# Seven tables selected in the first unit and ten in all others, with tables that land where their lower parts go

## The chip, the cores and the metric

The kernel runs on one core of one Trainium2 chip. The metric is the device time of one execution in microseconds. The core has five engines with queues of their own: TensorE (PE; its weight loads are PEld), VectorE (DVE), ScalarE (ACT), GpSimd (POOL) and SyncE (SP), which here only issues transfers.

## The reference

A recommendation model: 26 embedding tables are looked up for 2048 samples, all pairs of the 26 rows and the dense features are multiplied, and a small network follows.

```python
e = jnp.stack([tbl_0[ids[:, 0]], ..., tbl_25[ids[:, 25]]], axis=1)      # 2048 x 26 x 128
sd = jnp.einsum('bfd,bd->bf', e, r_dense_features)
ss = jnp.einsum('bfd,bgd->bfg', e, e)
iu, ju = jnp.triu_indices(26, k=1)
z = jnp.concatenate([r_dense_features, sd, ss[:, iu, ju]], axis=1)
h = jnp.concatenate([z, r_dense_features], axis=1)                      # 607 columns
h = jnp.maximum(h @ W_top1 + b_top1, 0.0)                               # 512
h = jnp.maximum(h @ W_top2 + b_top2, 0.0)                               # 256
y = h @ W_top3                                                          # 2048 x 1
```

Everything is float32. Twelve of the tables have 1000 rows; ten of those are in `CHOICE`.

## The kernel before

The samples are 16 tiles of 128, and two tiles are a unit. An embedding row gets into `eT` (features on partitions, one column per sample and field) in one of two ways.

- **Gathered.** GpSimd issues an indirect DMA for one table and one tile (`rows`, a ring of 29). TensorE transposes the rows in lots of up to four tables (`transpose_lot`, into `turned`), and ScalarE copies a lot into `eT` (`copy_lot`). `PER_UNIT` says how many tables are not gathered, so a tile has 26 minus that many gathers; `lots(T)` cuts them into lots, and `LOT_AT` gives the slots of a step in which lots are transposed (four lots: slots 0, 2, 4, 6; five lots: 0, 2, 3, 5, 6).
- **Selected.** The ten tables of `CHOICE` lie in SBUF, 1024 rows as 8 cells of 128. VectorE makes a one-hot matrix out of the ids (`make_part`, two cells at a time, a ring of 6 parts), TensorE multiplies table by one-hot (`select`), and ScalarE copies the result for both tiles of the unit (`copy_chosen`). A table is split into an upper part in float32r (`upper_part`, a cast by ScalarE) and a lower part, the rest (`lower_part`, a subtraction by VectorE); `select` then takes 16 matmuls per unit. Where a table is not split yet in unit 0 (those not in `SPLIT_FIRST`) the raw float32 table is used instead; the trace shows that as 16 matmuls of longer duration. Number k counts within `CHOICE`.

Before, the raw tables land in rooms that other tiles need later: three in `gram`, six in the half of `eT` that is used from unit 1 on, one in `pairs`. Waits on `table_lo_ready` keep those uses back.

The work runs in steps. The first part (unit 0) selects the tables of unit 0 and transposes tile 0, at the places that `EARLY_LOTS` gives (table number: lot). Then come steps s = 1 to 16 with 8 slots m each. In step s TensorE makes the Gram products of tile s - 1 (`multiply`, two batches in slot 0, two in slot 2), transposes the lots of tile s, selects the tables of the unit (s + 1) // 2, spread evenly over 15 slots of two steps (`cells_before`), and does the layers of an earlier tile (`layer`, `PIECE_AT`). So steps 1 and 2 select unit 1, and steps 13 and 14 select unit 7. Steps 15 and 16 select nothing. The products of a tile go to DRAM (`store`) and come back as pairs on partitions (`bring_back`), both issued by SyncE between its loads of ids (`load_spread`), each of which waits until VectorE has used the ring place. Every engine's order is what the code writes; the engines meet at semaphores.

Of the kernel before, what the change touches and what calls it, by code (L numbers as in the profile page):

```python
# [12 lines left out]
P = 128  # L13
# [18 lines left out]


CHOICE = [25, 24, 23, 22, 20, 18, 13, 12, 7, 6]
PER_UNIT = [9, 10, 10, 10, 10, 9, 9, 9]
NS = len(CHOICE)
SELECTED_ROWS = 1000
CELLS = 8
# [23 lines left out]

SPLIT_FIRST = [1, 3, 5, 7]
SPLIT_ORDER = SPLIT_FIRST + [k for k in range(NS) if k not in SPLIT_FIRST]
GRAM_ROOMS = 3

SLOTS = 8
LOT_AT = {4: [0, 2, 4, 6], 5: [0, 2, 3, 5, 6], 6: [0, 1, 3, 4, 6, 7]}  # L70
# [98 lines left out]
def dlrm_tower(nc, xT_in, ids_rows, ids_cols, tables, W_top1, b_top1, W_top2, b_top2, W_top3, out):  # L169
# [6 lines left out]
    with ExitStack() as ctx:  # L176
# [6 lines left out]
        def sem(name):  # L183
# [5 lines left out]
        row_of = sb("row_of", [P, CELLS])  # L189
        ident = sb("ident", [P, P])  # L190
        table_hi = sb("table_hi", [P, NS, CELLS, P], F32R)
        table_lo = sb("table_lo", [P, NS, CELLS, P], F32R)
        rows = sb("rows", [P, ROWS_RING, P])
        onehot = sb("onehot", [P, PARTS_RING, PART, UNIT], F32R)
# [12 lines left out]
        y_all = sb("y_all", [P, TILES])  # L207

        rooms = [flat[:, k * CELLS * P:(k + 1) * CELLS * P] for flat, count in (
                     (gram[:, :, :, :, :].rearrange("p b i g q -> p (b i g q)"), GRAM_ROOMS),
                     (eT[:, 2:4, :, :, :].rearrange("p t q i f -> p (t q i f)"), 6),
                     (pairs[:, :, :, :].rearrange("p b c s -> p (b c s)"), 1)) for k in range(count)]
        raws = [rooms[SPLIT_ORDER.index(k)] for k in range(NS)]
        w1x = h1T[:, :, :].rearrange("p c s -> p (c s)").rearrange("p (h n) -> p h n", h=2)

        turned = [pb(f"turned{i}", [P, 4, P]) for i in range(2)]
# [52 lines left out]
        def _(sp):  # L272
# [28 lines left out]

            def bring_back(T):
                u = T // 2
                if T == 0:
                    sp.wait_ge(table_lo_ready, NS)
                if T >= 4:
                    sp.wait_ge(layer_ready, PIECES * (T - 4) + L1)
                sp.wait_ge(gram_stored[T % 2], stored(T))
                for f0, fields, width, c, row in LOADS if T < TILES - 1 else LOADS[0::2]:
                    sp.dma_start(pairs[row:row + fields * width, u % 2, c, (T % 2) * P:(T % 2 + 1) * P],  # L310
                                 gram_dram[T][f0 * FIELDS:f0 * FIELDS + max(width, fields * FIELDS), :]
                                 .rearrange("(f w) s -> f w s", f=fields)[:, 0:width])\
                      .then_inc(pairs_in[T % 4], 16)
# [81 lines left out]
        def _(dve):  # L395
# [16 lines left out]

            def lower_part(k):
                dve.wait_ge(table_hi_ready, SPLIT_ORDER.index(k) + 1)
                nc.vector.tensor_tensor(table_lo[:, k, :, :].rearrange("p c d -> p (c d)"),  # L415
                                        raws[k][:, :],
                                        table_hi[:, k, :, :].rearrange("p c d -> p (c d)").bitcast(F32),
                                        ALU.subtract).then_inc(table_lo_ready, 1)
# [27 lines left out]
            for k in range(PER_UNIT[0]):  # L446
                for h in range(TABLE_PARTS):
                    if h == TABLE_PARTS // 2 and k in SPLIT_FIRST:
                        lower_part(k)
                    make_part(0, TABLE_PARTS * k + h)  # L450
            for n, k in enumerate(SPLIT_ORDER[len(SPLIT_FIRST):]):
                lower_part(k)
                for h in range(2 * n, min(2 * n + 2, PARTS_RING)):
                    make_part(1, h)

            for s in range(1, TILES + 1):
                if s == 2:
                    dve.wait_ge(w_in, 16 * WEIGHTS)
                    nc.vector.tensor_tensor(w1d[:, :], w1x[:, 0, :], w1x[:, 1, :], ALU.add).then_inc(w1d_ready, 1)
                for m in range(SLOTS):  # L460
                    for n in batches_at(m):
                        if copier(s - 1, n) == 0:
                            copy_products(s - 1, n)
                    u, w = window_of(s, m)
                    if u < UNITS and 0 < w < WINDOW:
                        for h in range(parts_by(u, w - 1), parts_by(u, w)):
                            make_part(u, h)
                    if u + 1 < UNITS and w == WINDOW:
                        for h in range(PARTS_RING):
                            make_part(u + 1, h)  # L470
                    for job, p in PIECE_AT.get((s, m), []):
                        layer(job, p)
            for p in range(PIECES):
# [3 lines left out]
        def _(act):  # L477
# [19 lines left out]
            def copy_chosen(u, k):  # L497

                i, t = FIRST_SPREAD[u] + k, 2 * u % ET_RING
                if k == 0:  # L500
                    free(2 * u + 1)
                    if u == 1:
                        act.wait_ge(table_lo_ready, PER_UNIT[0])
                act.wait_ge(parts_used, TABLE_PARTS * (i + 1))
                nc.scalar.copy(eT[:, t:t + 2, :, :, FIELDS - 1 - k].rearrange("p t q i -> p t i q"),  # L505
                               chosen_ps[i % 2][:, 0:UNIT].rearrange("p (t i q) -> p t i q", t=2, i=QUAD))\
                  .then_inc(chosen_out, 1)
# [8 lines left out]

            def copy_products(T, m):
                at = T * BATCHES + m
                if T == 0 and m == 0:
                    act.wait_ge(table_lo_ready, GRAM_ROOMS)  # L520
                if m < 2 and T >= 2:
                    act.wait_ge(gram_stored[T % 2], stored(T - 2))
                act.wait_ge(products_ready, at + 1)
                nc.scalar.copy(  # L524
                    gram[0:USED, T % 2, :, :, m * BATCH:(m + 1) * BATCH].rearrange("p i g k -> p k (i g)"),
                    product[m % 2][0:USED, 0:BATCH * PAIR * COLS].rearrange("p (k c) -> p k c", k=BATCH))\
                  .then_inc(products_out[1], 1)
# [20 lines left out]
            for k in range(PER_UNIT[0]):  # L548
                copy_chosen(0, k)
                if k in EARLY_LOTS:  # L550
                    copy_lot(0, EARLY_LOTS[k])
                if k == 6:
                    copy_dense(0)
                for n in {0: [3], 2: [5], 4: [7], 6: [0], 7: [2], 8: [4, 6, 8, 9]}.get(k, []):
                    upper_part(n)

            for s in range(1, TILES + 1):
                for m in range(SLOTS):
                    for n in batches_at(m):
                        if copier(s - 1, n) == 1:  # L560
                            copy_products(s - 1, n)
                    for n in lots_at(s, m):
                        copy_lot(s, n)
                    u, w = window_of(s, m)
                    if u < UNITS and w < WINDOW:
                        for k in range(cells_before(u, w) // CELLS, cells_before(u, w + 1) // CELLS):
                            copy_chosen(u, k)
                    if s % 2 == 1 and m == 1 and u < UNITS:
                        copy_dense(u)
# [139 lines left out]

EARLY_LOTS = {1: 0, 3: 1, 4: 2, 6: 3, 7: 4}


# [24 lines left out]
```

## Time and profile before

| | us |
|---|---|
| median of 3 runs | 363.79 |
| lowest and highest | 362.46, 365.43 |
| the profiled execution, whole | 365.14 |
| its span in the profile | 363.3 |

The page gives the busy share of the span: PE 346.6 us (95%), PEld 333.5 (92%), DVE 235.0 (65%), ACT 152.4 (42%), POOL 254.2 (70%). A PE matmul's end is modelled and matmuls overlap, so its busy share says little of how much room is left; the start-to-start distance of its instructions says more. GpSimd's 70% counts the gathers themselves (960 ns each, 264 of them) and not the 0.3 us between two of them. Times inside the kernel are counted from the start of the span.

### The profile page before, as it was taken

The numbers are of one execution on the slowest core, as the hardware profiler recorded it, in microseconds if no ns is written. First come the engines' busy times: TensorE is split into PE (matmuls) and PEld (weight loads), VectorE is DVE, ScalarE is ACT, GpSimd is POOL, SyncE is SP. The second block draws the span as 40 slices with busy tenths as digits, with TensorE's granted clock in tenths as the row PEclk, the third lists the DMA queues.
The fourth block names the chain that finished last, engine by engine and source line by source line (L and its number), as shares of the span: only waits on it lengthen the run. The fifth ranks groups of instructions, "written<-read, shape, count | busy, mean of one in ns | idle before, by whom it ended". The sixth has DMA issues, their size and how long they took to land.

```text
span 363.3 us, 10643 instructions
## 1 busy us (share of the span) xinstructions
PE 346.6 (95%) x4380; PEld 333.5 (92%) x4380; DVE 235.0 (65%) x738; ACT 152.4 (42%) x225; POOL 254.2 (70%) x271
## 2 busy tenths in 40 slices
PE   4999989999999999999999999999999999998876
PEld 3899888999999999999999999999999999997765
DVE  4799998666846867666756657566855767732212
ACT  1355764444353534444353544444263533342300
POOL 6777777777777777777777777777777777777000
PEclk9999999999999999999999999999999999999999
DMA  6997966565545554654645554455535553424130
GB/s 191 304 274 224 264 140 146 108 116 112 114 105 112 124 118 107 121 108 109 121 104 112 129 115 122 105 111 114 129 90 105 119 115 99 92 72 98 30 61 1
DMA packets 76443, 44.87 MB, mean 124 GB/s; under 512 B 53277, under 2 KB 70285, under 8 KB 76396
## 3 DMA queue, kind: packets, MB, share of 16 engines
q1 hardware_dynamic: 66302, 26.60, 32.5%
q0 software_dynamic: 8448, 17.32, 19.8%
q8 instruction: 35, 0.57, 0.6%
q10 hardware_dynamic: 1646, 0.29, 0.5%
q14 instruction: 12, 0.10, 0.1%
HBM read 38.41 MB, written 5.76 MB: 122 GB/s over the span
## 4 chain that ended last, share of the span: by engine, by line
PE 75%; DVE 8%; DMA 7%; POOL 3%; SPq 3%; issue 2%; ACT 1%; POOLq 0%; ACTq 0%
PE chosen_ps L596 16%; PE chosen_ps L598 16%; PE product L627 13%; PE layer_ps L661 11%; PE turned L609 7%; PE layer_ps L667 7%; DVE onehot L409 5%; PE layer_ps L635 3%; POOL rows L388 3%; DMA gram<-in_tbl 3%; DVE table_lo L415 2%; DMA pairs<-gram_dram 2%; PE layer_ps L672 1%; SPq L299 1%; DMA gram_dram<-gram 1%
## 5 line engine op out<-in xcount | busy, mean ns | idle before, releaser
L388 POOL DMA_INDIRECT rows<-in_tbl,ids x264 | 253.4, 960 | 81.4 <-issue 75.0
L409 DVE TENSOR_SCALAR onehot<-ids_spread,row_of 128x256 fp32r<-128x256 int32 x608 | 189.2, 380 | 4.3 <-DMA ids_spread<-in_ids_rows 4.3
L596 PE MATMUL chosen_ps<-onehot,table_hi 128*128 128x256 f32 x568 | 149.8, 299 | 1.2 <-DVE onehot L409 1.2
L598 PE MATMUL chosen_ps<-onehot,table_lo 128*128 128x256 f32 x568 | 140.4, 282 | 0.0
L596 PEld LDWEIGHTS chosen_ps<-onehot,table_hi 128*128 128x128 f32 x568 | 107.6, 190 | 2.2 <-DVE onehot L409 1.7
L598 PEld LDWEIGHTS chosen_ps<-onehot,table_lo 128*128 128x128 f32 x568 | 108.2, 191 | 0.1
L505 ACT COPY eT<-chosen_ps 128x256 f32<-128x256 f32 x76 | 48.6, 640 | 75.8 <-PE chosen_ps L598 64.3
L493 ACT COPY eT<-turned 128x512 f32<-128x512 f32 (+1 forms) x72 | 48.3, 671 | 55.6 <-PE turned L609 54.2
L524 ACT COPY gram<-product 118x416 f32<-118x416 f32 x58 | 50.0, 923 | 46.8 <-PE product L627 46.8
L438 DVE TENSOR_SCALAR h1T<-layer_ps,b 128x128 f32<-128x128 f32 x62 | 21.7, 350 | 58.5 <-PE layer_ps L661 58.5
L627 PE MATMUL product<-eT 128*54 128x52 f32 x2048 | 57.9, 214 | 1.5 <-issue 0.8
L627 PEld LDWEIGHTS product<-eT 128*54 128x54 f32 x2048 | 53.9, 130 | 5.8 <-issue 1.1
L661 PE MATMUL layer_ps<-pairs,w1p 117*128 117x128 f32 x372 | 51.6, 275 | 0.2 <-DMA pairs<-gram_dram 0.2
L661 PEld LDWEIGHTS layer_ps<-pairs,w1p 117*128 117x128 f32 x372 | 46.3, 191 | 0.4 <-DMA pairs<-gram_dram 0.4
L609 PE MATMUL turned<-ident,rows 128*128 128x128 f32 x264 | 42.6, 280 | 2.6 <-DMA rows<-in_tbl,ids 2.6
L609 PEld LDWEIGHTS turned<-ident,rows 128*128 128x128 f32 x264 | 29.7, 141 | 5.5 <-DMA rows<-in_tbl,ids 3.6
L667 PE MATMUL layer_ps<-h1T,w 128*128 128x128 f32 x256 | 33.4, 275 | 1.1 <-DVE h1T L438 1.1
L667 PEld LDWEIGHTS layer_ps<-h1T,w 128*128 128x128 f32 x256 | 31.1, 192 | 1.4 <-DVE h1T L438 1.4
L441 DVE TENSOR_SCALAR h2T<-layer_ps,b 128x128 f32<-128x128 f32 x32 | 11.2, 350 | 31.2 <-PE layer_ps L667 31.2
L635 PE MATMUL layer_ps<-xT,w1d 128*128 128x128 f32 x124 | 24.2, 276 | 0.0
L593 PE MATMUL chosen_ps<-onehot,eT 128*128 128x256 f32 x80 | 20.6, 416 | 3.1 <-DMA eT<-in_tbl 3.1
L593 PEld LDWEIGHTS chosen_ps<-onehot,eT 128*128 128x128 f32 x80 | 16.5, 212 | 6.0 <-DMA eT<-in_tbl 3.5
(31 smaller groups left out, 88.9 us busy)
## 6 DMA issues: line engine op xcount, KB each, us to landing
ids_spread<-in_ids_rows SPq DMA_DIRECT2D x76, 128.0 KB
gram_dram<-gram SPq DMA_DIRECT2D x62, 87.8 KB
rows<-in_tbl,ids POOLq DMA_INDIRECT x264, 2.9
eT<-in_tbl SPq DMA_DIRECT2D x6, 512.0 KB, 7.2
pairs<-gram_dram SPq DMA_DIRECT2D x31, 58.5 KB
gram<-in_tbl SPq DMA_DIRECT2D x3, 512.0 KB, 7.7
xT<-in_xT SPq DMA_DIRECT2D x8, 128.0 KB
w1p<-in_W_top SPq DMA_DIRECT2D x1, 702.0 KB
```

Of the source, the lines that this page charges most:

```text
L388: nc.gpsimd.indirect_dma_start(out=rows[:, at % ROWS_RING, :], out_offset=None, in_=tables[TABLE_OF[f]], in_offset=bass.IndirectOffsetOnAx ...
L409: made = nc.vector.tensor_scalar(onehot[:, at % PARTS_RING, j, :], ids_spread[:, i % IDS_RING, :], row_of[:, c:c + 1], None, ALU.is_equal)
L493: nc.scalar.copy(eT[:, T % ET_RING, :, :, f0:f0 + k].rearrange("p q i f -> p i q f"), turned[L % 2][:, 0:k, :].rearrange("p f (i q) -> p i ...
L505: nc.scalar.copy(eT[:, t:t + 2, :, :, FIELDS - 1 - k].rearrange("p t q i -> p t i q"), chosen_ps[i % 2][:, 0:UNIT].rearrange("p (t i q) -> ...
L524: nc.scalar.copy(gram[0:USED, T % 2, :, :, m * BATCH:(m + 1) * BATCH].rearrange("p i g k -> p k (i g)"), product[m % 2][0:USED, 0:BATCH * ...
L593: last = nc.tensor.matmul(chosen_ps[i % 2][:, 0:UNIT], raws[k][:, c * P:(c + 1) * P], hot.bitcast(F32), start=(c == 0), stop=(c == CELLS - 1))
L596: nc.tensor.matmul(chosen_ps[i % 2][:, 0:UNIT], table_hi[:, k, c, :], hot, start=(c == 0), stop=False)
L598: last = nc.tensor.matmul(chosen_ps[i % 2][:, 0:UNIT], table_lo[:, k, c, :], hot, start=False, stop=(c == CELLS - 1))
L609: last = nc.tensor.transpose(turned[L % 2][:, k, :], rows[:, (FIRST_ROW[T] + f - 1) % ROWS_RING, :], ident[:, :])
L627: last = nc.tensor.matmul(product[m % 2][half * HALF:half * HALF + PAIR * FIELDS, k * PAIR * COLS:(k + 1) * PAIR * COLS], eT[:, T % ET_RIN ...
L661: last = nc.tensor.matmul(bank[:, 0:P], w1p[0:PC, c, p * P:(p + 1) * P], pairs[0:PC, u % 2, c, first:first + P], start=False, stop=(c == C ...
L667: last = nc.tensor.matmul(bank[:, 0:P], w2[:, c, (p - L1) * P:(p - L1 + 1) * P], h1T[:, c, first:first + P], start=(c == 0), stop=(c == L1 ...
```

## The change

`PER_UNIT` goes from 9, 10, 10, 10, 10, 9, 9, 9 to 7, 10, 10, 10, 10, 10, 10, 10. Tiles 0 and 1 gather 19 rows instead of 17, tiles 10 to 15 gather 16 instead of 17: 262 gathers instead of 264. Selected tables go from 76 to 77. Raw tables land in `table_raw`, which shares its memory with `table_lo`, so the subtraction overwrites the raw table in place; the rooms in `gram`, `eT` and `pairs` and the three waits for them are gone. A lower part of a table that unit 0 uses raw now waits until TensorE has used it. Tables 7, 8 and 9 are cast in slots 1, 3, 5 of step 1 and subtracted in slots 2, 4, 6. `SPLIT_FIRST` loses table 7, and the early lots move to other tables.

```diff
-PER_UNIT = [9, 10, 10, 10, 10, 9, 9, 9]
+PER_UNIT = [7, 10, 10, 10, 10, 10, 10, 10]
...
-SPLIT_FIRST = [1, 3, 5, 7]
+SPLIT_FIRST = [1, 3, 5]
 SPLIT_ORDER = SPLIT_FIRST + [k for k in range(NS) if k not in SPLIT_FIRST]
-GRAM_ROOMS = 3
+
+SPLIT_LATE = {7: (1, 2), 8: (3, 4), 9: (5, 6)}
...
         table_hi = sb("table_hi", [P, NS, CELLS, P], F32R)
+
+        with nc.sbuf_tensor("table_raw", [P, NS, CELLS, P], F32) as table_raw:
+            pass
         table_lo = sb("table_lo", [P, NS, CELLS, P], F32R)
...
-        rooms = [flat[:, k * CELLS * P:(k + 1) * CELLS * P] for flat, count in (
-                     (gram[:, :, :, :, :].rearrange("p b i g q -> p (b i g q)"), GRAM_ROOMS),
-                     (eT[:, 2:4, :, :, :].rearrange("p t q i f -> p (t q i f)"), 6),
-                     (pairs[:, :, :, :].rearrange("p b c s -> p (b c s)"), 1)) for k in range(count)]
-        raws = [rooms[SPLIT_ORDER.index(k)] for k in range(NS)]
+        raws = [table_raw[:, k, :, :].rearrange("p c d -> p (c d)") for k in range(NS)]
...
             def bring_back(T):
                 u = T // 2
-                if T == 0:
-                    sp.wait_ge(table_lo_ready, NS)
...
             def lower_part(k):
                 dve.wait_ge(table_hi_ready, SPLIT_ORDER.index(k) + 1)
+                if k not in SPLIT_FIRST and k < PER_UNIT[0]:
+
+                    dve.wait_ge(parts_used, TABLE_PARTS * (k + 1))
...
-            for n, k in enumerate(SPLIT_ORDER[len(SPLIT_FIRST):]):
+            for n, k in enumerate(SPLIT_ORDER[len(SPLIT_FIRST):PER_UNIT[0]]):
                 lower_part(k)
...
+                    if s == 1:
+                        for k, (_, lower) in SPLIT_LATE.items():
+                            if lower == m:
+                                lower_part(k)
...
                 if k == 0:
                     free(2 * u + 1)
-                    if u == 1:
-                        act.wait_ge(table_lo_ready, PER_UNIT[0])
...
-                if T == 0 and m == 0:
-                    act.wait_ge(table_lo_ready, GRAM_ROOMS)
...
-                for n in {0: [3], 2: [5], 4: [7], 6: [0], 7: [2], 8: [4, 6, 8, 9]}.get(k, []):
+                for n in {0: [3], 2: [5], 4: [0], 5: [2], 6: [4, 6]}.get(k, []):
                     upper_part(n)
...
+                    if s == 1:
+                        for k, (upper, _) in SPLIT_LATE.items():
+                            if upper == m:
+                                upper_part(k)
...
-EARLY_LOTS = {1: 0, 3: 1, 4: 2, 6: 3, 7: 4}
+EARLY_LOTS = {1: 0, 2: 1, 4: 2, 5: 3, 6: 4}
```

What moves, at three places. First TensorE at the end of the first part, before (table 8, used raw, ahead of the products of tile 0; the last lot of tile 0 is one row):

```order
L609 MATMUL turned0<-ident,rows 128x128
L593 MATMUL chosen_ps0<-onehot,eT 128x256 x8
L627 MATMUL product0<-eT 54x52 x16
L627 MATMUL product1<-eT 54x52 x16
L609 MATMUL turned1<-ident,rows 128x128 x4
```

and after (table 6 is the last one):

```order
L612 MATMUL turned1<-ident,rows 128x128 x4
L596 MATMUL chosen_ps0<-onehot,table_raw 128x256 x8
L612 MATMUL turned0<-ident,rows 128x128 x3
L630 MATMUL product0<-eT 54x52 x16
L630 MATMUL product1<-eT 54x52 x16
L612 MATMUL turned1<-ident,rows 128x128 x4
```

The products of tile 0 come two tables earlier, and a lot of three rows stands right ahead of them.

Second, VectorE from the end of the first part into step 1, before:

```order
L409 TENSOR_SCALAR onehot<-ids_spread,row_of 128x256 x16
L415 TENSOR_TENSOR table_lo<-eT,table_hi 128x1024
L409 TENSOR_SCALAR onehot<-ids_spread,row_of 128x256 x12
L415 TENSOR_TENSOR table_lo<-eT,table_hi 128x1024
...
L415 TENSOR_TENSOR table_lo<-eT,table_hi 128x1024 x2
L415 TENSOR_TENSOR table_lo<-pairs,table_hi 128x1024
L409 TENSOR_SCALAR onehot<-ids_spread,row_of 128x256 x36
L459 TENSOR_TENSOR w1d<-h1T 128x512
```

and after:

```order
L405 TENSOR_SCALAR onehot<-ids_spread,row_of 128x256 x4
L414 TENSOR_TENSOR table_lo<-table_raw,table_hi 128x1024
L405 TENSOR_SCALAR onehot<-ids_spread,row_of 128x256 x10
L414 TENSOR_TENSOR table_lo<-table_raw,table_hi 128x1024
L405 TENSOR_SCALAR onehot<-ids_spread,row_of 128x256 x10
L414 TENSOR_TENSOR table_lo<-table_raw,table_hi 128x1024
L405 TENSOR_SCALAR onehot<-ids_spread,row_of 128x256 x12
L414 TENSOR_TENSOR table_lo<-table_raw,table_hi 128x1024
```

Three lower parts that stood together ahead of step 1 now stand between the one-hots of step 1.

Third, TensorE in step 15, slots 2 to 4, before (the third lot of tile 15 ahead of the second layer of tile 13):

```order
L661 MATMUL layer_ps0<-pairs,w1p 128x128 x3
L609 MATMUL turned1<-ident,rows 128x128 x4
L667 MATMUL layer_ps1<-h1T,w2 128x128 x4
L667 MATMUL layer_ps0<-h1T,w2 128x128 x4
L672 MATMUL layer_ps1<-w3,h2T 128x1 x2
```

and after:

```order
L664 MATMUL layer_ps0<-pairs,w1p 128x128 x3
L670 MATMUL layer_ps1<-h1T,w2 128x128 x4
L670 MATMUL layer_ps0<-h1T,w2 128x128 x4
L612 MATMUL turned0<-ident,rows 128x128 x4
L675 MATMUL layer_ps1<-w3,h2T 128x1 x2
```

The third lot moves behind the second layer; the fourth is then the last, and the fifth, of one row, is gone.

## Rows read from the trace of the kernel before

**Rows 1.** Busy time by stretch (length, then each engine's busy time and count; clock, DMA share, GB/s).

```profile
76.61:118.38 41.77, 41.77 (x555) 41.05 (x556) 27.91 (x94) 18.35 (x27) 31.71 (x34) 1.00 0.54 111
...
201.91:241.87 39.96, 39.96 (x540) 39.23 (x541) 25.75 (x86) 17.98 (x27) 30.19 (x33) 1.00 0.51 114
241.87:281.92 40.05, 40.05 (x540) 39.33 (x542) 26.07 (x86) 18.31 (x28) 30.29 (x33) 1.00 0.52 111
281.92:321.90 39.98, 39.98 (x538) 39.26 (x538) 27.21 (x88) 16.98 (x26) 30.22 (x33) 1.00 0.48 106
321.90:338.95 17.05, 14.14 (x210) 12.70 (x210) 4.51 (x11) 4.85 (x7) 11.20 (x12) 1.00 0.36 80
```

**Rows 2.** The chain that ended last, around 338 us (start, length, what).

```profile
335.51 2.59 DMA rows<-in_tbl,ids
...
338.14 0.34 PE turned L609
...
338.95 1.03 PE product L627 x32
```

**Rows 3.** Time line of GpSimd (start, length, instruction, idle before it and its releaser).

```profile
6.67 0.94 POOL L388 DMA_INDIRECT rows<-in_tbl,ids  x1 [0.30 <-issue]
...
51.02 0.94 POOL L388 DMA_INDIRECT rows<-in_tbl,ids  x1 [0.30 <-issue]
...
53.51 0.94 POOL L388 DMA_INDIRECT rows<-in_tbl,ids  x1 [0.30 <-PE turned L609]
```

**Rows 4.** Time line of TensorE and ScalarE in step 15.

```profile
331.80 0.66 PE L609 MATMUL turned<-ident,rows 128*128 128x128 f32 x4 [1.16 <-DMA rows<-in_tbl,ids]
...
334.78 0.58 PE L672 MATMUL layer_ps<-w,h2T 128*128 128x1 f32 x4 [0.54 <-DVE h2T L441]
...
338.14 0.33 PE L609 MATMUL turned<-ident,rows 128*128 128x128 f32 x1 [0.74 <-DMA rows<-in_tbl,ids]
...
337.44 0.67 ACT L493 COPY eT<-turned 128x512 f32<-128x512 f32 x1 [4.28 <-PE turned L609]
```

**Rows 5.** The chain around 310 us: four transposes, one select matmul.

```profile
312.64 0.44 PE turned L609 x4
313.08 0.12 PE chosen_ps L596
```

**Rows 6.** Time line of TensorE up to the start of step 2.

```profile
6.65 6.12 PE L593 MATMUL chosen_ps<-onehot,eT 128*128 128x256 f32 x16 [3.06 <-DMA eT<-in_tbl]
...
15.33 0.66 PE L609 MATMUL turned<-ident,rows 128*128 128x128 f32 x4 [0.66 <-DMA rows<-in_tbl,ids]
...
33.47 3.62 PE L593 MATMUL chosen_ps<-onehot,eT 128*128 128x256 f32 x16
37.86 1.81 PE L627 MATMUL product<-eT 128*54 128x52 f32 x64 [0.77 <-issue]
...
52.97 0.27 PE L609 MATMUL turned<-ident,rows 128*128 128x128 f32 x1
56.14 1.81 PE L627 MATMUL product<-eT 128*54 128x52 f32 x64
57.88 0.66 PE L609 MATMUL turned<-ident,rows 128*128 128x128 f32 x4
```

**Rows 7.** Instructions of GpSimd from 0 to 51.97 us, by line.

```profile
L388 POOL DMA_INDIRECT rows<-in_tbl,ids x38 | 37.9, 998 | 12.5 <-issue 11.3 <-DMA ids<-in_ids_cols 1.2
```

**Rows 8.** Busy time by stretch again; the last but one column is the DMA share.

```profile
6.00:16.00 10.00, 8.70 (x37) 7.38 (x38) 8.73 (x27) 1.70 (x2) 7.56 (x9) 1.00 0.94 295
51.00:57.00 6.00, 6.00 (x73) 5.49 (x74) 6.00 (x21) 2.54 (x5) 4.72 (x5) 1.00 0.65 112
```

**Rows 9.** The page's DMA issues: queue, operation, count, median us to landing.

```profile
rows<-in_tbl,ids POOLq DMA_INDIRECT x264, 2.9
```

**Rows 10.** Who waited for whom, 38 to 56.1 us (us in total, times, longest).

```profile
PE chosen_ps L596 <- DVE onehot L409: 1.2, 1, 1.2
```

**Rows 11.** Time line of VectorE in step 1.

```profile
45.95 11.37 DVE L409 TENSOR_SCALAR onehot<-ids_spread,row_of 128x256 fp32r<-128x256 int32 x36
```

## The prediction

> **What bounds the kernel now.** I read the table by stretches first, cut where TensorE starts the Gram products of a step, then the chain of work that ended last, then GpSimd's gathers, then the time line of TensorE at the two ends of the kernel. In the stretches [rows 1] the column to see is TensorE's busy time against the length of the stretch: 41.77 us of 41.77, 39.96 of 39.96, 40.05 of 40.05. From step 3 to the end of step 14 TensorE never waits; a pair of steps costs what its instructions cost. A pair that selects ten tables takes 41.77 us (steps 5 to 8 read the same), one that selects nine takes 39.96 to 40.05. The chain at the end [rows 2] tells of a second bound: before the last tile's Gram products at 338.95 stands GpSimd, with its last gather issued at 335.51 and landed 2.59 us later. GpSimd issues a gather every 1.25 us (51.02, then 53.51 two gathers later), and nothing holds it up: the gap of 0.30 us is the same whether the profile names TensorE or nothing [rows 3]. So the kernel is balanced: TensorE is full in the middle, and in step 15 it waits 1.16 and 0.74 us for gathered rows [rows 4]. Whichever of the two gets more work sets the end.
>
> **Part 1: three more tables selected late, six gathers fewer.** Units 5, 6 and 7 go from nine tables to ten. They are selected in steps 9 to 14, the three stretches of 39.96, 40.05 and 39.98 us [rows 1], together 119.99. After the change each of these pairs holds what the pair at 76.61 holds, 41.77 us. That is 3 x 41.77 - 119.99 = +5.3 us. By instructions it is the same: 16 select matmuls at 0.12 us are 1.9 us, less two transposes at 0.44/4 = 0.11 us [rows 5], gives 1.7 us for each of three units. All of it lies on the full engine, none beside it. The six gathers saved (7.5 us of GpSimd) lie on the engine that is then no longer the last. **+5.3 us.**
>
> **Part 2: unit 0 selects seven tables, tiles 0 and 1 gather 19 rows each.** Before, TensorE starts its first Gram products at 37.86 [rows 6]. Without tables 7 and 8 (the last one is 33.47 to 37.09) it could start up to 5.7 us earlier; the gather of row 19 and the copies behind it leave perhaps 3.4 of that, some 34.5. But in step 1 it has to transpose all of tile 1 by slot 6, and tile 1 now ends with gather 38 and not 34. Gather 38 is issued at 51.02 [rows 3, 7], in the kernel after as in the kernel before, since nothing holds GpSimd. Before, TensorE took the last lot of tile 1 at 52.97 [rows 6]; 3.4 us earlier is 49.6, and there it now has to stand until the row has landed. How long a gather takes to land has two ends in the trace. The short one is 2.59 us [rows 2]. The long one is some 8.6 us: the fourth gather was issued at 6.67 [rows 3] and TensorE waited for its lot until 15.33 [rows 6], while the tables were loading and the DMA engines were 0.94 busy [rows 8]. The median is 2.9 [rows 9]. From 51 to 57 us the share is 0.65 [rows 8], nearer to the 0.54 of the middle [rows 1] than to that load; I take 3.5, landed at 54.5. Behind the lot in TensorE's queue stand the selects of slots 6 and 7: before, 52.97 to 56.14 is 3.17 us with one transpose, with three it is 3.4. Step 2 starts at 57.9 instead of 56.14, +1.8 us. The first lot of step 2 then needs gather 42, four gathers later at 56.0; at 3.5 us it is there at 59.5, and TensorE asks at 57.9 + 1.74 = 59.6 (two product batches take 57.88 - 56.14). It is that close, so I add 0.5 for it. With both landings at 2.6 us the term is 53.6 + 3.4 - 56.14 = +0.9; with 6 us for one of them it is +4.3; 8.6 us I leave out, since no table loads stand there any more. The whole gain of the shorter first part is spent on this wait. **+2.3 us (0.9 to 4.3).**
>
> After that no further wait follows: 16 gathers take 20.0 us, and a step takes 20.9 on average, so GpSimd draws ahead again.
>
> The Trainium skill (DMA: Bandwidth & Descriptors, "Issuing engines are not separate DMA queues") says that transfers started by different engines end up on the same 16 DMA engines and interleave. By that rule the store and the return of tile 0's products, which SyncE issues a few microseconds earlier than before, fall upon gather 38 itself, and the sum goes to the upper bound of this term, 371.4; by the row of the median it stays at its lower half. No row of before shows gather 38 under that load.
>
> **Part 3: step 15.** Tile 15 now has 16 rows in four lots. TensorE comes some 7.6 us later and GpSimd's last row 2.5 us earlier, so the waits of 1.16 and 0.74 us go [rows 4]. The lot of four that ScalarE copies from 337.44 becomes the last one: 1.16 earlier that is 336.3, plus its 0.67 us of copying and 0.04 to the first product gives 337.0, against 338.95. The wait of 0.54 us for h2T at 334.78 [rows 4] is covered by a lot that moves behind the second layer, but the second layer then waits as long for h1T, which the wait for rows had hidden. **-2.0 us** (-1.4 if both waits stand, -2.5 if neither). From there to the end, 24.35 us, nothing changes.
>
> **Part 4: the splits.** Ten casts and ten lower parts before, as many after; they move. Tables 0, 2, 4 and 6 are split right behind unit 0, tables 7, 8 and 9 in step 1 between the one-hots. That costs nothing as long as VectorE has the one-hots ready. Before, VectorE made TensorE wait 1.2 us in step 1 [rows 10]. Now 16 one-hots stand ahead of step 1 no more, 5.1 us by the pace of 36 in 11.37 us [rows 11]; the last one-hot of step 1 is then made near 52 us, when TensorE still waits for gather 38. The cover is that wait; without it the cost would be 1 to 2 us, but then the term of part 2 shrinks by as much. That table loads wait for nothing now, and that the return of tile 0 no longer waits for the splits, gains nothing, since in neither kernel does TensorE wait long for those pairs. **0.**
>
> **Sum.** 363.30 + 5.3 + 2.3 - 2.0 = 368.9 us of span; with the 1.84 us that lie around the span 370.7, against 365.14 for the profiled execution. The median of the runs is 363.79, 1.35 below it; the same 5.6 us on the median give **369.4 us**.
>
> **Rivals.**
> Gathers still set the end (faster). If TensorE did the extra selects in time that it does not use, the end would follow GpSimd: 262 gathers for 264, 2.5 us less, 361.3. For it speaks the chain of before, which ends in gathers; against it the stretches without any idle time. It decides if TensorE reaches step 15 before about 321.4; by the sum it comes there at 321.90 + 7.6 = 329.5. The median of before alone scatters from 362.46 to 365.43, so this rival and a lucky median share 7 in 100.
>
> The start keeps a little (within 1%). Landings at their shortest and both small waits of step 15 gone give 363.79 + 0.9 + 5.3 - 2.5 = 367.5, and the scatter of the medians can put that under 1%, which is about what a measurement of this kernel can tell from no change. 18 in 100.
>
> The clock falls in the waits (slower still). TensorE stands still in step 1 for about 3 us at slot 5 and 2 us at slot 6. The granted clock is 1.00 in every stretch of before, but no wait so long lies in them. The price can be read from the first table: after a wait of 3.06 us its 16 matmuls took 6.12 us, and the same 16 took 3.62 later [rows 6]. A table or two at that pace is 2 to 4 us, 371.4 to 373.4. 10 in 100. The Trainium skill (TensorE: Matmul & The Clock Gate, part 1) says that the array drops from 2.4 to 1.2 GHz after a stretch without work; by that rule the time would be near 372.
>
> VectorE is late (slower still). The lower parts of tables 4 and 6 wait for ScalarE, which now casts them behind the dense copy and the last lot of tile 0. If that takes 1 to 2 us more than I count, one-hots and not gathers end the waits of step 1: 370.4 to 371.4. 10 in 100.
>
> **How the numbers follow.** The forecast has 55 in 100. The bounds of the terms give 367.5 and 363.79 + 4.3 + 5.3 - 1.4 = 372.0; to hold 8 in 10 the range goes from 366.0 (the scatter of both medians) to 372.4. Faster by over 1% (under 360.2): 0.07. Within 1%: 0.18. Slower by over 1% (over 367.4): 0.55 + 0.10 + 0.10 = 0.75.
>
> **What the profile after would show.** Part 1: the pairs of steps 9 to 14 at 41.77 us, TensorE full. Part 2: first Gram products near 34.5; two waits for gathered rows in step 1, of microseconds each; step 2 starting between 57 and 60. Part 3: no wait for rows in step 15, and the last gather issued near 333.0. Part 4: no long wait for one-hots. The prediction is wrong if step 2 starts before 56, if the late pairs stay near 40 us, or if a wait appears that I place nowhere.

## The result: 1.8% slower

The changed kernel takes 370.39 us (median of 4 runs, 368.12 to 372.99), the kernel before 364.09 us (4 runs, 362.46 to 365.43). The ratio is 1.018 (95% interval 1.0135 to 1.0222), +6.3 us by the medians. 369.4 was forecast, with a range of 366.0 to 372.4. The profiled execution took 372.99 us, the slowest of the four; its span is 371.2, where the other three have 368.5, 368.6 and 366.2. The trace is of the execution that lost most.

The stretches of the kernel after, cut as in [rows 1], columns the same:

```profile
61.70:81.67 19.97, 19.97 (x269) 19.62 (x269) 10.93 (x37) 9.17 (x14) 15.09 (x17) 1.00 0.46 102
81.67:123.44 41.77, 41.77 (x554) 41.05 (x553) 28.07 (x94) 18.52 (x27) 31.41 (x35) 1.00 0.48 112
...
206.97:248.74 41.77, 41.77 (x554) 41.05 (x553) 27.91 (x94) 18.33 (x27) 31.71 (x34) 1.00 0.51 115
248.74:290.50 41.76, 41.76 (x553) 41.04 (x552) 27.56 (x94) 18.36 (x27) 31.70 (x34) 1.00 0.54 111
290.50:332.27 41.77, 41.77 (x553) 41.05 (x553) 29.09 (x96) 17.21 (x25) 31.71 (x34) 1.00 0.47 107
332.27:347.29 15.02, 13.64 (x209) 12.64 (x208) 4.51 (x11) 4.45 (x6) 2.04 (x3) 1.00 0.22 40
347.29:371.20 23.91, 18.03 (x236) 16.45 (x236) 6.30 (x16) 1.76 (x2) 0.00 (x0) 1.00 0.17 32
```

Read against [rows 1]: the three late pairs are 41.77, 41.76 and 41.77 us instead of 39.96, 40.05 and 39.98, +5.3. The stretch from step 15 to the last products is 15.02 instead of 17.05, -2.0. Steps 3 to 8 are the same to 0.01 us. Two stretches of the kernel before that [rows 1] leave out:

```profile
56.14:76.61 20.47, 20.29 (x271) 19.75 (x272) 13.05 (x42) 9.14 (x14) 15.59 (x17) 1.00 0.56 127
338.95:363.30 24.35, 18.04 (x236) 16.46 (x236) 6.32 (x16) 1.79 (x2) 0.00 (x0) 1.00 0.15 26
```

Against these the tail is 0.4 us shorter and step 2 0.5 us. What is left is the start: step 2 begins at 61.70, not at 56.14 [rows 6]. The time line of TensorE up to there, columns as in [rows 6]:

```profile
29.22 0.66 PE L612 MATMUL turned<-ident,rows 128*128 128x128 f32 x4 [0.95 <-DMA rows<-in_tbl,ids]
29.71 3.62 PE L596 MATMUL chosen_ps<-onehot,table_raw 128*128 128x256 f32 x16
33.17 0.49 PE L612 MATMUL turned<-ident,rows 128*128 128x128 f32 x3
35.03 1.81 PE L630 MATMUL product<-eT 128*54 128x52 f32 x64 [1.37 <-ACT eT L514]
39.10 0.66 PE L612 MATMUL turned<-ident,rows 128*128 128x128 f32 x4 [2.26 <-DMA rows<-in_tbl,ids]
...
50.84 0.66 PE L612 MATMUL turned<-ident,rows 128*128 128x128 f32 x4 [0.61 <-DMA rows<-in_tbl,ids]
...
57.50 0.90 PE L612 MATMUL turned<-ident,rows 128*128 128x128 f32 x3 [4.59 <-DMA rows<-in_tbl,ids]
61.70 1.81 PE L630 MATMUL product<-eT 128*54 128x52 f32 x64
```

The first products come 2.8 us earlier than before, and then TensorE stands three times for gathered rows of tile 1. The last wait is 4.59 us, for gather 38 (the 38th gather that GpSimd issues, the last of tile 1). Behind it the last lot and the 20 selects take until 61.70. The chain shows how long that gather was under way, 5.54 us (start, length, what):

```profile
31.62 7.43 DMA rows<-in_tbl,ids
...
51.91 5.54 DMA rows<-in_tbl,ids
57.50 0.90 PE turned L612 x3
58.40 0.21 PE chosen_ps L599
```

The last row holds something else: a select matmul took 0.21 us where [rows 5] has 0.12. The granted clock (last but two column) fell twice between the first products and step 2:

```profile
12.73:40.03 27.30, 22.30 (x191) 19.86 (x190) 24.34 (x62) 15.00 (x22) 20.90 (x22) 1.00 0.99 310
40.03:43.45 3.42, 3.42 (x18) 3.38 (x16) 2.49 (x8) 1.93 (x4) 2.50 (x4) 0.50 0.47 142
43.45:57.10 13.65, 8.86 (x122) 8.28 (x120) 11.03 (x28) 7.67 (x12) 10.60 (x11) 1.00 0.58 105
57.10:60.52 3.42, 3.02 (x14) 3.02 (x15) 0.99 (x4) 0.56 (x1) 2.75 (x3) 0.50 0.45 134
```

Both stretches at 0.50, that is 1.2 GHz, follow waits of TensorE: 1.37 and 2.26 us ahead of the first, 4.59 us ahead of the second. In the kernel before, the clock held at 1.00 from 12 us to the end.

At the other end, TensorE no longer waits for rows, and GpSimd issues its last gather 12 us before TensorE takes the row (345.94). The first four rows answer to [rows 4], the last to [rows 2, 3]:

```profile
341.55 2.02 PE L670 MATMUL layer_ps<-h1T,w 128*128 128x128 f32 x16 [0.54 <-DVE h1T L437]
343.41 0.60 PE L612 MATMUL turned<-ident,rows 128*128 128x128 f32 x4
345.94 0.60 PE L612 MATMUL turned<-ident,rows 128*128 128x128 f32 x4
347.29 1.81 PE L630 MATMUL product<-eT 128*54 128x52 f32 x64 [0.75 <-ACT eT L496]
...
333.98 0.94 POOL L384 DMA_INDIRECT rows<-in_tbl,ids  x1 [0.30 <-issue]
```

### The profile page after: what moved, and what is told of

Same layout as the page of the kernel before. It is cut to its first block, busy times and chain, and to the rows that moved or that the text cites. A ratio compares the mean times of both kernels' runs of the same rounds, so it can differ in the third digit from the quotient of the medians.

```text
span 371.2 us, 10669 instructions
## 1 busy us (share of the span) xinstructions
PE 348.7 (94%) x4394; PEld 336.7 (91%) x4394; DVE 235.7 (64%) x746; ACT 152.5 (41%) x220; POOL 253.3 (68%) x269
## 4 chain that ended last, share of the span: by engine, by line
PE 84%; POOL 7%; DMA 5%; issue 3%; DVE 1%; ACT 0%; ACTq 0%
PE chosen_ps L599 18%; PE chosen_ps L601 18%; PE product L630 14%; PE layer_ps L664 11%; PE turned L612 8%; PE layer_ps L670 8%; POOL rows L384 7%; PE layer_ps L638 4%; DMA rows<-in_tbl,ids 3%; PE layer_ps L675 2%; DMA pairs<-gram_dram 1%; DMA ids<-in_ids_cols 0%; PE chosen_ps L664 0%; DVE h1T L437 0%; ACT gram L523 0%
## 5 line engine op out<-in xcount | busy, mean ns | idle before, releaser
L599 PE MATMUL chosen_ps<-onehot,table_hi 128*128 128x256 f32 x584 | 154.8, 300 | 0.0
L601 PE MATMUL chosen_ps<-onehot,table_lo 128*128 128x256 f32 x584 | 146.1, 285 | 0.0
L601 PEld LDWEIGHTS chosen_ps<-onehot,table_lo 128*128 128x128 f32 x584 | 113.4, 194 | 0.0
L599 PEld LDWEIGHTS chosen_ps<-onehot,table_hi 128*128 128x128 f32 x584 | 112.7, 193 | 0.0
L496 ACT COPY eT<-turned 128x512 f32<-128x512 f32 (+1 forms) x66 | 46.0, 697 | 50.4 <-PE turned L612 49.8
L630 PE MATMUL product<-eT 128*54 128x52 f32 x2048 | 57.9, 215 | 2.3 <-ACT eT L514 1.4
L596 PE MATMUL chosen_ps<-onehot,table_raw 128*128 128x256 f32 x64 | 17.4, 434 | 3.4 <-DMA table_raw<-in_tbl 3.4
L638 PEld LDWEIGHTS layer_ps<-xT,w1d 128*128 128x128 f32 x124 | 19.3, 192 | 0.2
## 6 DMA issues: line engine op xcount, KB each, us to landing
pairs<-gram_dram SPq DMA_DIRECT2D x31, 58.5 KB
```

Source lines behind the costliest of these rows:

```text
L496: nc.scalar.copy(eT[:, T % ET_RING, :, :, f0:f0 + k].rearrange("p q i f -> p i q f"), turned[L % 2][:, 0:k, :].rearrange("p f (i q) -> p i ...
L599: nc.tensor.matmul(chosen_ps[i % 2][:, 0:UNIT], table_hi[:, k, c, :], hot, start=(c == 0), stop=False)
L601: last = nc.tensor.matmul(chosen_ps[i % 2][:, 0:UNIT], table_lo[:, k, c, :], hot, start=False, stop=(c == CELLS - 1))
L630: last = nc.tensor.matmul(product[m % 2][half * HALF:half * HALF + PAIR * FIELDS, k * PAIR * COLS:(k + 1) * PAIR * COLS], eT[:, T % ET_RIN ...
L638: nc.tensor.matmul(bank_of(job, p)[:, 0:P], w1d[:, p * P:(p + 1) * P], xT[:, job // 2 % X_RING, job % 2 * P:job % 2 * P + P], start=True, ...
```

## The experiments

The theory to test: TensorE sets the end; the late tables cost 5.3 us less 2.0, and the rest is lost in step 1, where the lots of tile 1 wait for gathers and selects queue behind them. The rivals: the gathers still set the end; the new split costs something; the fallen clock does; the cause lies outside step 1.

### The parts one by one

**late_three.** The kernel before with the late tables alone.

```diff
-PER_UNIT = [9, 10, 10, 10, 10, 9, 9, 9]
+PER_UNIT = [9, 10, 10, 10, 10, 10, 10, 10]
```

> The kernel before with three more selected tables late (units 5 to 7 take ten), nothing else. If TensorE sets the end once it has more work: the pairs of steps 9 to 14 take 41.8 us each (+5.3 us), the waits for rows in step 15 go (-2.0 us), together +3.3 us, ratio 1.009. If nothing of the late tables were absorbed: +5.3 us, 1.015. If the gathers set the end: 258 gathers instead of 264, -7.5 us, 0.98.

Measured: 1.0123 (1.0088 to 1.0159), 367.40 us against 363.46. The stretches of steps 9 to 14 and of step 15:

```profile
202.38:244.14 41.76, 41.76 (x553) 41.03 (x552) 27.56 (x94) 18.36 (x27) 31.68 (x34) 1.00 0.52 115
244.14:285.91 41.77, 41.77 (x554) 41.04 (x553) 27.92 (x94) 18.35 (x27) 31.70 (x34) 1.00 0.52 113
285.91:327.68 41.77, 41.77 (x554) 41.05 (x553) 29.20 (x96) 17.20 (x25) 31.70 (x34) 1.00 0.46 106
327.68:342.71 15.03, 13.63 (x210) 12.64 (x209) 4.51 (x11) 4.46 (x6) 0.18 (x1) 1.00 0.19 31
```

Both stretches are as in the sum, and the gathers, 7.5 us fewer, bring nothing. The medians differ by 3.9 us where 3.3 was expected, which is at the lower end of the interval. This part is about two thirds of the loss; the intervals of 1.012 and 1.018 overlap, so the share is not sharp.

**seven_only.** The changed kernel with nine tables late.

```diff
-PER_UNIT = [7, 10, 10, 10, 10, 10, 10, 10]
+PER_UNIT = [7, 10, 10, 10, 10, 9, 9, 9]
```

> The changed kernel with nine tables again in units 5 to 7, so only the first part is shorter; 268 gathers. If both bounds hold as I say: TensorE starts step 2 about 2 to 5 us late, but in step 15 it waits for rows again, since the last gather is issued 5.0 us later than in the kernel before (near 340.5); +5.0 us, ratio 1.014. If only TensorE counted: +2 to +5 less what step 15 gives, about 1.005 to 1.01, with no wait for rows in step 15. If the shorter first part were a gain: under 1.0.

Measured: 1.0149 (1.0121 to 1.0177), 369.05 us. Step 2 starts at 58.75, and now TensorE waits for rows twice more, in step 13 and in step 15, with the last gather issued at 340.47 as counted:

```profile
300.68 0.65 PE L612 MATMUL turned<-ident,rows 128*128 128x128 f32 x4 [1.65 <-DMA rows<-in_tbl,ids]
...
336.87 0.66 PE L612 MATMUL turned<-ident,rows 128*128 128x128 f32 x4 [2.08 <-DMA rows<-in_tbl,ids]
...
340.47 0.95 POOL L384 DMA_INDIRECT rows<-in_tbl,ids  x1 [0.31 <-issue]
```

The two parts don't add: 1.012 and 1.015 alone, 1.018 together. Seven tables in unit 0 give GpSimd four more gathers, and the late tables are what takes them off it again. Each part alone puts too much on one of the two engines.

**in_place_nine.** Split in place, no waits for rooms, but nine tables first and nine late.

```diff
-PER_UNIT = [7, 10, 10, 10, 10, 10, 10, 10]
+PER_UNIT = [9, 10, 10, 10, 10, 9, 9, 9]
-SPLIT_FIRST = [1, 3, 5]
+SPLIT_FIRST = [1, 3, 5, 7]
-SPLIT_LATE = {7: (1, 2), 8: (3, 4), 9: (5, 6)}
+SPLIT_LATE = {9: (1, 2)}
-                for n in {0: [3], 2: [5], 4: [0], 5: [2], 6: [4, 6]}.get(k, []):
+                for n in {0: [3], 2: [5], 4: [7], 6: [0], 7: [2], 8: [4, 6, 8]}.get(k, []):
-EARLY_LOTS = {1: 0, 2: 1, 4: 2, 5: 3, 6: 4}
+EARLY_LOTS = {1: 0, 3: 1, 4: 2, 6: 3, 7: 4}
```

> Tables split in place and the waits for the rooms gone, but nine tables in unit 0 and nine late, as before; only table 9 is split in step 1. If the way the tables are split costs nothing: ratio 1.000 within 0.4%, step 2 starting near 56 us. If the split in place, or the moved casts, cost something of their own: 1.004 or more, with TensorE waiting for one-hots in step 1.

Measured: 0.9978 (0.9951 to 1.0004), step 2 at 56.27. Splitting in place, without the waits for rooms, costs nothing that can be told here; the loss comes with `PER_UNIT`. This kernel splits only table 9 in step 1, not 7 and 8 as well. For those two the trace of the changed kernel must do: between 30 and 62 us TensorE waits for no one-hot.

### The start

All kernels in this table but the first have seven tables in unit 0. It has what their traces show: when gather 38 was issued and how long until it landed, when TensorE started steps 2 and 4 (first product), and the ratio.

| kernel | gather 38 | step 2 | step 4 | ratio (interval) |
|---|---|---|---|---|
| before | no lot of tile 1 needs it | 56.1 | 97.9 | |
| changed | 51.91 + 5.54 | 61.7 | 103.0 | 1.018 (1.0135 to 1.0222) |
| seven_only | 50.65 + 3.88 | 58.8 | 100.1 | 1.015 |
| lots_behind | 50.52 + 6.66 | 58.4 | 101.3 | 1.020 (1.0166 to 1.0237) |
| warm | 51.38 + 5.11 | 59.4 | 102.3 | 1.018 (1.0153 to 1.0203) |
| return_later | 51.85 + 3.06 | 57.8 | 101.3 | 1.0175 (1.0127 to 1.0222) |
| all_three | 51.54 + 5.70 | 58.5 | 101.2 | 1.014 (1.0097 to 1.0182) |
| ids_later | TensorE had it at 54.56 | 57.4 | 104.2 | one run, 373.5 us |
| store_later | 52.18 + 2.43 | 57.5 | 105.2 | one run, 374.18 us |
| all_four | 51.78 + 2.5, not waited for | 57.7 | 104.0 | 1.0245 (1.0198 to 1.0292) |

Each row is one execution, the changed kernel's its slowest. In the eight kernels with ten tables late, what follows the start of step 4 takes 266.8 to 268.3 us of the span. By this, as an estimate, the executions of the changed kernel near its median (spans 368.5 and 368.6) reached step 4 near 101 us and not at 103. That is where lots_behind, return_later and all_three stand, so a step 4 earlier than 103.0 is not yet a gain on the median.

**lots_behind.** The last two lots of tile 1 behind the selects.

```diff
 def lots_at(s, m):
+    if s == 1:
+        return {0: [0], 2: [1], 4: [2]}.get(m, [])
...
+def lots_behind(s, m):
+    return {6: [3], 7: [4]}.get(m, []) if s == 1 else []
...
                         select(u, range(cells_before(u, w), cells_before(u, w + 1)))
+                    for n in lots_behind(s, m):
+                        transpose_lot(s, n)
```

> The changed kernel with the last two lots of tile 1 transposed behind the selects of slots 6 and 7 of step 1, not ahead of them. If step 2 is late because 20 select matmuls stand behind a lot that waits for gather 38: step 2 starts about 1 us after the last lot of tile 1 lands (near 55 to 58.5 us), 2.5 to 4 us earlier than in the changed kernel, ratio to before about 1.010. If the lateness has another cause (one-hots, clock alone): step 2 at 60 or later and 1.018 as now.

Measured: 1.0201. The selects stood in the way as said: step 2 starts 1.24 us after gather 38 has landed (57.18 to 58.42), in the changed kernel 4.25 (57.45 to 61.70). But the ratio is 1.020 and not the expected 1.010. The clock was at 0.50 again from 59.4 to 62.8, now during work with no wait behind it, and step 2 took 21.5 us instead of 20.0. Step 3 still began 1.75 us earlier than in the changed kernel's trace, which is that kernel's slowest execution.

**warm.** Idle transposes of the identity in the waits.

```diff
+WARM = {(0, 3): 8, (1, 0): 14, (1, 3): 6, (1, 4): 28}
...
             def transpose_lot(T, n):
                 L, lot = FIRST_LOT[T] + n, lots(T)[n]
+                warm(T, n)
...
+            def warm(T, n):
+                for _ in range(WARM.get((T, n), 0)):
+                    nc.tensor.transpose(layer_ps[1][:, 0:P], ident[:, :], ident[:, :])
```

> The changed kernel with idle transposes of the identity into a spare bank put into TensorE's waits of the start (8, 14, 6 and 28 of them ahead of four lots). If the clock that falls in those waits costs time of its own: the granted clock stays 1.00 after the first microseconds, step 2 begins about 3.4 us after the last lot of tile 1 has landed and not 4.2, and the ratio to before drops from 1.018 to about 1.013 (some 1 to 3 us). If the fallen clock lies beside waiting anyway: 1.018, and the added work may cost a few tenths.

Measured: 1.0178. The clock held: 1.00 over the whole start. From the last lot to step 2 it is 2.86 us and not 4.2, so the fallen clock had cost 1.3 us there. The ratio shows none of it. Part of it went into a wait for the next late gather, in step 3, where the changed kernel has none:

```profile
56.54 0.55 PE L614 MATMUL turned<-ident,rows 128*128 128x128 f32 x3 [0.92 <-DMA rows<-in_tbl,ids]
59.40 1.81 PE L637 MATMUL product<-eT 128*54 128x52 f32 x64
...
82.69 0.66 PE L614 MATMUL turned<-ident,rows 128*128 128x128 f32 x4 [1.51 <-DMA rows<-in_tbl,ids]
```

That lot needs gather 58.

**return_later.** SyncE sends for tile 0's pairs after gather 38 has landed.

```diff
             def bring_back(T):
+                if T == 0:
+                    sp.wait_ge(landed[1][4], 16 * len(lots(1)[4]))
```

> The changed kernel, but SyncE sends for the pairs of tile 0 only when the last lot of tile 1 has landed. If their return delays gather 38: it lands within 3 to 4 us of its issue and not 5.5, step 2 starts 1.5 to 2.5 us earlier, the pairs of tile 0 come just in time; ratio about 1.013. If the ids that go out just before it are what delays the gather, or it is chance: landing 5 to 6 us as before, ratio 1.018 or more.

Measured: 1.0175. Gather 38 landed after 3.06 us and step 2 began at 57.8, 3.9 us earlier than in the changed kernel's profile; TensorE then waited 0.70 us for gather 42 and 1.37 us for gather 58, and the ratio did not drop to the expected 1.013.

**all_three.** The three edits together (20 idle transposes ahead of the last lot).

> The changed kernel with the last two lots of tile 1 behind the selects, the waits filled with idle transposes, and the pairs of tile 0 sent for later. If the start loses what these three take back, step 2 starts near 55 to 56 us, as before the change, at full clock; left over is 5.3 - 2.0 = 3.3 us, ratio 1.009. If the start costs something else as well: 1.013 or more.

Measured: 1.014 (1.0097 to 1.0182), the lowest of this group, with intervals that overlap. Expected was 1.009 if nothing else cost time, so the three do not take the start back. Gather 38 took 5.70 us although the return was held. So the return alone is not what delays it.

**ids_later, store_later, all_four.** What SyncE does while gathers 36 to 38 are under way, held piece by piece: the ids of tables 6 to 8 and the return (ids_later), the store too (store_later), the ids with the other three edits (all_four).

```diff
+                if s == 1:                                                  # store_later
+                    sp.wait_ge(landed[1][4], 16 * len(lots(1)[4]))
                 store(s - 1)
+                if s == 1:                                                  # ids_later, all_four
+                    sp.wait_ge(landed[1][4], 16 * len(lots(1)[4]))
```

> The changed kernel, but after the store of tile 0 SyncE holds its ids (unit 1, tables 6 to 8) and the return of the pairs until the last lot of tile 1 has landed. If the ids that leave at 50 to 53.5 us delay gathers 36 to 38: they land 2.5 to 3.5 us after the issue of gather 38 (5.5 in the changed kernel, 5.7 and 3.1 in two runs with only the return held). If the store does it: 5 us or more.

> The changed kernel with the store of tile 0, the ids and the return all held until the last lot of tile 1 has landed. Nothing of SyncE's is then under way beside gathers 36 to 38: landing 2.5 to 3 us after the issue of gather 38 if transfers of SyncE delay it at all, 5 us if something else does. TensorE later waits for the pairs of tile 0, so the time itself says nothing here.

> Lots behind the selects, waits filled with idle transposes, ids and return held. If the start alone keeps the changed kernel behind: step 2 near 55.5, ratio down to 1.009. If the gathers of the next tiles hold TensorE as soon as it gets ahead, gather 58 above all (issued near 77.2, wanted 1.7 us into step 3): step 4 starts at 99.3 us or later (97.9 before, 103.0 in the changed kernel) however early step 2 starts, and the ratio stays at 1.012 to 1.014.

Measured: in all three gather 38 is early, landed within 2.5 us. In ids_later TensorE has it at 54.56, 2.5 us after the issue at 52.06, with the store sent as always; in store_later it is 2.43 us. What SyncE sends after the store, in the changed kernel and in ids_later:

```profile
50.08 3.50 SPq L276 DMA_DIRECT2D ids_spread<-in_ids_rows  x3
53.63 2.83 SPq L306 DMA_DIRECT2D pairs<-gram_dram  x4
...
54.53 1.29 SPq L276 DMA_DIRECT2D ids_spread<-in_ids_rows  x3
55.87 2.90 SPq L306 DMA_DIRECT2D pairs<-gram_dram  x4
```

So the store does not matter. The return alone is not it (all_three), which leaves the three loads of ids, 128 KB each: 2.4 to 2.5 us in three runs without them, 3.06 to 6.66 in six with them. No run holds the ids and lets the return go. But held until 54.5 both fall upon the next gathers. The time line of TensorE in ids_later:

```profile
54.56 0.55 PE L614 MATMUL turned<-ident,rows 128*128 128x128 f32 x3 [1.58 <-DMA rows<-in_tbl,ids]
63.10 0.66 PE L614 MATMUL turned<-ident,rows 128*128 128x128 f32 x4 [3.87 <-DMA rows<-in_tbl,ids]
```

And gather 42 in its chain (start, length):

```profile
57.05 6.01 DMA rows<-in_tbl,ids
```

The delay moved from gather 38 to gather 42 (3.87 us of waiting here, 3.43 in all_four, where the same gather took 6.11), and each kernel reached step 4 later than the changed one. all_four came out at 1.0245; its interval lies above that of all_three, the same kernel with the ids not held, and overlaps that of the changed kernel. The expectation of 1.009 or 1.012 to 1.014 was wrong: I had counted the held transfers as gone. Whether it is the ids or the return, now close together, that delays gather 42 these runs do not separate.

### One late table only

**in_place_late_one.** in_place_nine with ten tables in unit 7.

```diff
-PER_UNIT = [9, 10, 10, 10, 10, 9, 9, 9]
+PER_UNIT = [9, 10, 10, 10, 10, 9, 9, 10]
```

> Split in place, nine tables in unit 0 and in units 5 and 6, ten in unit 7: one table late. TensorE gets 1.8 us more, but its waits for rows in step 15 (1.9 us in all) go, so nothing is left over: ratio to before 0.996 to 1.001, and about the same as with nine everywhere late. If a late table costs its full price at once: 1.002 to 1.005.

Measured: 0.9975 (0.9954 to 0.9995). The pair of steps 13 and 14 takes 41.87 us, the full price, and from step 15 to the last products it is 15.02, so the waits give it back.

```profile
281.38:323.25 41.87, 41.87 (x555) 41.14 (x554) 29.47 (x96) 17.61 (x26) 31.76 (x34) 1.00 0.47 107
323.25:338.27 15.02, 13.63 (x209) 12.63 (x208) 4.51 (x11) 4.46 (x6) 7.55 (x8) 1.00 0.32 66
```

It looked like a version faster than both, so it ran again.

**late_one_again.**

> The same kernel as in in_place_late_one (split in place, nine tables in units 0, 5 and 6, ten in unit 7), again, on more rounds. If it is a little faster than the kernel before: ratio 0.996 to 0.999 with its interval below 1. If the first measurement was luck: 1.000 within 0.2%.

Measured: 1.001 (0.9989 to 1.0031), 363.36 us against 363.13. The first gain was luck. One late table costs nothing that can be told, at most 0.3% by this interval, and it gains nothing.

## Why the prediction held, and where it did not

**Part 1, +5.3.** Right: 125.3 us for steps 9 to 14 against 119.99, TensorE full throughout. late_three shows it alone.

**Part 2, +2.3 (0.9 to 4.3).** Right in kind, too small in size. By the medians the start is left with 6.3 - 5.3 + 2.0 = 3.0 us, inside the bounds; this is a remainder and was not measured by itself. In the profiled execution it is +5.6 at step 2, or 5.1 after step 2 (19.97 us against 20.47), outside them, and step 2 began at 61.70, outside the 57 to 60 that was named. The 3.8 us between 57.9 and 61.7 are three things. Gather 38 was issued 0.9 later than before (a few of GpSimd's instructions took longer). It landed in 5.54 us where 3.5 was taken; other profiles had 3.06 to 6.66. And the last lot and the selects behind it took 4.25 us instead of 3.4, at the lower clock. The landing is the term that was mis-sized most: the load to compare with was what SyncE sends in the same microseconds, the ids, and not the average share of the DMA engines.

The waits were also not the ones named. Some 3 us at slot 5 and 2 us at slot 6 were forecast; there were 0.61 and 4.59. And a wait of 2.26 us for the first lot of tile 1, at 39.10, was placed nowhere, which is one of the signs by which the prediction called itself wrong. That gather, issued at 31.62, took 7.43 us, while SyncE's loads of weights, `xT` and ids were under way and the DMA share was 0.99.

That the median came within 1 us of the forecast is in part luck: the four executions differ by 5 us, and the slowest, 372.99, lies above the range.

**"After that no further wait follows".** Wrong as a statement, though it did not show in the changed kernel, which came too late for it. Once TensorE got ahead (warm, return_later) it waited 1.4 to 1.5 us for gather 58. The rate of GpSimd was right and its position was left out: four gathers more are a lead of 5.0 us less, and a step gives back only 0.9 of it.

**Part 3, -2.0.** Right: 15.02 against 17.05, no wait for rows, the wait for h2T exchanged for one for h1T. The tail behind it was not quite unchanged, 23.91 against 24.35.

**Part 4, 0.** Right as far as tested: in_place_nine for the split in place; for tables 7 and 8 in step 1 the trace alone, without a wait for a one-hot.

**Rivals.** The gathers did not bound the changed kernel, but they do bound seven_only. The clock did fall around the waits, as the third rival had it, and cost less than its lower price of 2 us: 1.3 us at the last lot. The first fall stood ahead of another wait. The rival had read its price from 6.12 us against 3.62 [rows 6], but [rows 8] has the granted clock at 1.00 in that stretch, so no row ties that pace to the clock; 0.21 us against 0.12 for a select is what these traces show. The Trainium skill (TensorE: Matmul & The Clock Gate, part 1) says that the array goes down to 1.2 GHz after a stretch without work; the trace agrees, with 0.50 granted from 40.03 and from 57.10, behind and during waits. The sum with it was 372, and the median came out at 370.39. VectorE was not late: its last one-hots and lower parts of step 1 were done by 55.7, when TensorE still waited.

The Trainium skill's other rule (DMA: Bandwidth & Descriptors, "Issuing engines are not separate DMA queues"), that transfers of all engines interleave on the same 16 DMA engines, fits ids_later: gather 38 lands in 2.5 us with SyncE's ids and return held and in 5.5 with them not held, and gather 42 in 6.01 when they fall upon it. The prediction named the store and the return as the load, and that was wrong: the store ran in ids_later all the same, and with only the return held gather 38 took 3.06 us once (return_later) and 5.70 once (all_three).

What stays open: why gather 38 took only 3.06 us in return_later and 3.88 in seven_only, though the ids were sent (from 48.53 and from 50.09 us, in the changed kernel from 50.08). One profile a kernel does not tell how far these landings scatter by themselves. And no run wins back the loss at the start: the best, all_three, has 1.014, and its interval overlaps that of the changed kernel. That the start costs some 3 us rests on the traces, on the remainder above and on seven_only.

## What to carry to other kernels

Where two engines are both full, count the change on each of them and at each meeting point by position (which gather, issued when), not only by rate: in a queue that never stalls number 38 has nearly the same time in every version, here 50.5 to 52.2 us. Fewer instructions at the start bought nothing here, because what comes next is fixed by such a queue, and a transfer that was held back to clear the way for one consumer was in the way of the next. And work that goes to the last steps of a full engine costs its full price, except for as much as that engine waited there before.

## What the runs showed of the hardware

- A gather of 128 rows of 512 bytes took 2.43 us from issue to landing with nothing of SyncE's beside it (store_later) and 2.59 at the end of the kernel before [rows 2]. It took 3.06 to 6.66 us with three loads of ids beside it, and 7.43 while weights, `xT` and ids were loading (the changed kernel, from 31.62).
- Filling TensorE's waits with transposes kept the granted clock at 1.00 (warm). In all_three, where 2.03 us of waiting were left ahead of the last lot, it still fell, to a mean of 0.59 from 59 to 62 us. In the changed kernel TensorE waited 1.37 us, worked 1.8 us and waited 2.26 us before the clock fell at 40.03; a select matmul then takes 0.21 us instead of 0.12.
